# GpSimd's gamma powers and decay-mask steps between the fourth and the fifth root computation

## The diff under test

GpSimd issues the powers of gamma, the eight mask steps and the final copy after `a_norm(3)` and ahead of `a_norm(4)`, where before they came after `a_norm(7)`. On VectorE the two small operations that give GpSimd gamma itself (`gden`, `gpow[0]`) stand in slot 1 and no longer in slot 3. Nothing is added or removed.

```diff
--- before.py
+++ after.py
@@ -276,9 +276,6 @@
                 nc.gpsimd.tensor_tensor(mask[:, 0:T], mask[:, 0:T] if n else bits[:, BITS, :], factor[:, n % 2, :],
                                         ALU.mult).then_inc(mask_steps, 1)
 
-            for g in range(GROUPS):
-                a_norm(GROUPS + g)
-
             pool.wait_ge(gam, 2)
             for n in range(1, BITS):
                 if n > 1:
@@ -292,6 +289,9 @@
             pool.wait_ge(mask_steps, BITS)
             nc.gpsimd.tensor_copy(mask[:, T:MW], mask[:, 0:MW - T]).then_inc(mask_ready, 1)
 
+            for g in range(GROUPS):
+                a_norm(GROUPS + g)
+
             def rsqrt(n, i):
                 pool.wait_ge(mv_ready[n], i)
                 nc.gpsimd.tensor_tensor(bve[:, n, :], bmv[:, n, :, 1], epst[:], ALU.add).then_inc(ve_ready[n], 1)
@@ -516,6 +516,10 @@
                     a_normalise(g, g, ln1_ready)
                 if slot == 1:
                     a_stats_of(3, group(3), x_in[3], 16)
+                    dve.wait_ge(exp_scal, 1)
+                    nc.vector.tensor_scalar(gden[:], edec[:, 0:1], 1.0, None, ALU.add).then_inc(gam, 1)
+                    dve.wait_ge(gam, 1)
+                    nc.vector.reciprocal(gpow[:, 0:1], gden[:]).then_inc(gam, 1)
                 if slot == 2:
 
                     dve.wait_ge(win_in, 16)
@@ -532,12 +536,6 @@
                     nc.vector.tensor_tensor(lo[:].rearrange("p t n -> p (t n)"), raw[:, slot - 3, :],
                                             hi[:].rearrange("p t n -> p (t n)").bitcast(F32),
                                             ALU.subtract).then_inc(w_low, 1)
-                if slot == 3:
-
-                    dve.wait_ge(exp_scal, 1)
-                    nc.vector.tensor_scalar(gden[:], edec[:, 0:1], 1.0, None, ALU.add).then_inc(gam, 1)
-                    dve.wait_ge(gam, 1)
-                    nc.vector.reciprocal(gpow[:, 0:1], gden[:]).then_inc(gam, 1)
 
             nc.vector.memset(warm[:], 0.0).then_inc(warm_ready, 1)
             a_stats_of(0, group(0), x_in[0], 16)
```

## What the kernel has to compute

```python
x = x + attn_a(layernorm(x))        # softmax((xQ^T)(xK^T)^T / sqrt(128)) @ x VO, 8 sequences of 256 tokens
x = x + ffn(layernorm(x))           # 8 trees of 255 nodes, DEPTH 7: silu(logits) on the path taken, else 0, @ W_out^T
x = x + attn_b(layernorm(x))        # decayed linear attention: gamma = sigmoid(decay), weight gamma**(t-1-s) for s < t
x = x + ffn(layernorm(x))

def _layernorm(x, axis=-1, eps=1e-05):
    m = jnp.mean(x, axis=axis, keepdims=True)
    v = jnp.var(x, axis=axis, keepdims=True)
    return (x - m) / jnp.sqrt(v + eps)
...
    gamma = jax.nn.sigmoid(decay)
    log_gamma = jnp.log(gamma)
...
    diffs = jnp.maximum(p[:, None] - 1 - p[None, :], 0)
    causal = (p[:, None] > p[None, :]).astype(jnp.float32)
    M = jnp.exp(diffs * log_gamma) * causal
```

## The kernel as it stood

| | |
|---|---|
| median of 3 runs | 281.97 us (280.75 to 283.06) |
| profiled execution | 280.67 us, span 278.9 us |
| busy, share of the span | PE 96%, DVE 71%, ACT 65%, POOL 20% |
| granted TensorE clock, mean | 0.999 |
| chain that ended last | PE 79%, POOL 9%, DVE 5% |
| PE busy, 28 to 36 us | 6.73 of 8.00 us |
| PE busy, 36 to 60 us | 23.88 of 24.00 us |
| first FFN matmul (L773) | 35.64 us |
| load of `bits` | issued at 3.9 us, 10.3 us to landing |
| `factor` (L271), 8 times | 914 / 928 / 1895 ns (shortest, median, longest) |
| `mask` (L276), 128x256 product | 0.68 to 1.43 us |
| `win_lo`, `wout_lo` (L532) on DVE | 2.26 us each, at 19.03 and 24.87 us |

### One profiled run, no edit

How to read it: one execution, slowest core, us unless ns; L and a number is a source line. 1 busy time by engine, 2 the same in 40 slices (tenths; PEclk the granted TensorE clock), 3 DMA queues, 4 the chain that set the end, 5 groups by cost and what they waited for, 6 DMA issues and landing times.

```text
span 278.9 us, 3888 instructions
## 1 busy us (share of the span) xinstructions
PE 267.0 (96%) x1223; PEld 198.1 (71%) x1240; DVE 198.9 (71%) x397; ACT 180.9 (65%) x273; POOL 56.7 (20%) x72
## 2 busy tenths in 40 slices
PE   7899899999969999999999999999999999999995
PEld 2568687777758767787678767787677777777773
DVE  4987787987856689847976679747865566566663
ACT  2398577776745666657665666747677777767681
POOL 4400113089970031302140031302100000000000
PEclk9999999999999999999999999999999999999999
DMA  7800000000000000000000000000010010001001
GB/s 221 374 0 4 0 0 2 0 0 0 1 4 0 0 0 0 0 0 0 2 0 0 0 0 0 0 0 0 0 38 1 0 37 1 0 0 40 0 0 38
DMA packets 5194, 5.31 MB, mean 19 GB/s; under 512 B 384, under 2 KB 4672, under 8 KB 4928
## 3 DMA queue, kind: packets, MB, share of 16 engines
q1 hardware_dynamic: 4672, 4.78, 5.0%
q10 hardware_dynamic: 512, 0.40, 0.5%
HBM read 4.14 MB, written 1.05 MB: 19 GB/s over the span
## 4 chain that ended last, share of the span: by engine, by line
PE 79%; POOL 9%; DVE 5%; issue 2%; DMA 2%; ACT 1%; SPq 0%; DVEq 0%; POOLq 0%
PE ps L805 28%; PE ps L773 10%; PE ps L774 9%; PE ps L775 9%; PE ps L801 9%; POOL factor L271 4%; PE ps L685 4%; POOL mask L276 3%; PE ps L711 2%; DMA xs<-in_x 2%; DVE stats L455 2%; PE ps L858 1%; PE ps L849 1%; PE ps L841 1%; POOL rstd L264 1%
## 5 line engine op out<-in xcount | busy, mean ns | idle before, releaser
L392 ACT ACTIVATE act_buf<-ps,col_sb 128x512 f32<-128x512 f32 x128 | 81.2, 686 | 50.2 <-PE ps L801 30.8
L562 DVE TENSOR_TENSOR al<-act_buf,ah 128x1024 fp32r<-128x1024 f32 x63 | 80.1, 1272 | 19.1 <-ACT ah L404 19.1
L556 DVE TENSOR_SCALAR dec<-ps,col_sb 127x512 bf16<-127x512 f32 x64 | 47.9, 748 | 31.2 <-PE ps L775 29.1
L404 ACT CAST ah<-act_buf 128x1024 fp32r<-128x1024 f32 x63 | 66.0, 1048 | 2.0
L773 PE MATMUL ps<-xh,win_lo 128*128 (+1 forms) x128 | 62.5, 488 | 0.1
L805 PE MATMUL ps<-ah,wout_lo 128*128 128x512 f32 x128 | 52.3, 409 | 0.0
L774 PE MATMUL ps<-xl,win_hi 128*128 (+1 forms) x128 | 50.7, 396 | 0.0
L805 PE MATMUL ps<-ah,wout_hi 128*128 128x512 f32 x128 | 50.4, 394 | 0.0
L775 PE MATMUL ps<-xh,win_hi 128*128 (+1 forms) x128 | 50.4, 393 | 0.0
L805 PE MATMUL ps<-al,wout_hi 128*128 128x512 f32 x128 | 40.3, 394 | 0.0
L801 PE MATMUL ps<-dec,penalty 128*128 128x512 bf16 x111 | 34.8, 383 | 1.3
(11 more groups left out here) (99 smaller groups left out, 275.5 us busy)
## 6 DMA issues: line engine op xcount, KB each, us to landing
xs<-in_x SPq DMA_DIRECT2D x4, 256.0 KB, 4.9
act_buf<-in_w_in SPq DMA_DIRECT2D x1, 1024.0 KB, 7.5
act_buf<-in_w_out SPq DMA_DIRECT2D x1, 1024.0 KB, 9.4
out_tokens<-xs SPq DMA_DIRECT2D x3, 256.0 KB, 2.3
bits<-in_bits_c SPq DMA_DIRECT2D x1, 576.0 KB, 10.3
sq_sb<-in_squares ACTq DMA_DIRECT2D x1, 256.0 KB, 4.5
out_tokens<-xs SPq DMA_DIRECT2D x2, 128.0 KB, 1.9
qk_sb<-in_q_k ACTq DMA_DIRECT2D x1, 64.0 KB, 3.6
```

Source lines behind the costliest of these rows:

```text
L392: nc.scalar.activation(act_buf[:, a, j, :], ps[2 * pair + j][:], ACT.Silu, bias=bias[:, 2 * t + j:2 * t + j + 1]).then_inc(acts_ready, 1)
L404: nc.scalar.copy(ah[:, a, :, :], act_buf[:, a, :, :]).then_inc(high_ready, 1)
L556: nc.vector.tensor_scalar(dec[0:INNER, t % DBUF, :], ps[2 * (t % PAIRS)][0:INNER, :], bias[0:INNER, 2 * t:2 * t + 1], 0.0, ALU.add, ALU.is ...
L562: nc.vector.tensor_tensor(al[:, a, :, :], act_buf[:, a, :, :], ah[:, a, :, :].bitcast(F32), ALU.subtract).then_inc(low_ready, 1)
```

## Timing with the edit

The edit cost 1.5% of the run time.

The changed kernel takes 286.0 us (median of 4 runs, 285.58 to 286.24) against 281.36 us before (4 runs, 280.45 to 283.06). The ratio is 1.0153, with a 95% interval of 1.0116 to 1.0191: slower by about 1.5%. The profiled execution took 286.24 us, with a span of 284.4 us against 278.9 before. The ratios of the experiments are taken against 14 further runs of the kernel before (280.46 to 283.44 us, median 282.3); a fifteenth, of 446.19 us at a mean clock of 0.559, was in a slow state and is left out.

A forecast was written before the change was run, and what follows sets the result against it. TensorE was taken to set the pace without gaps from about 36 us. A late root costing 5.4 us, less 2.04 us returned, left a balance of 3.4 us; with 1 us for the clock, 286.3 us, range 283.3 to 289.0 us.

The forecast's parts named there:

- The gap that grows: TensorE's wait before the transposes of group 0: the moved block ends near 35 us, making the fifth root late, +5.4 us.
- the gap that closes: TensorE's wait before transposing `r` in the first decayed attention: with the mask built earlier it vanishes, returning 2.04 us.
- The rival: Moved block on GpSimd takes about 17 us, fifth root under 2 us late, about 281.5 us; held less likely (within 1%: 0.23).
- The clock: TensorE's attention work after the gap at 30 us: clock may fall to 1.2 GHz, charged 1 us as an estimate.

## Looking back

### Why the prediction was right in its total, and where its terms were off

The main cause of the slowdown is that GpSimd works through its orders in sequence, and the moved block was longer than the idle time it was put into: 20.94 us of powers, mask steps and copy (14.19 to 35.13 us) into a slot of 15.37 us. The fifth inverse root, for which the transposes of group 0 and behind them the first FFN round wait, came 5.57 us later than before the change, and TensorE's wait in front of these transposes grew from 1.27 to 6.59 us. With only four of the eight steps ahead of that root the block fitted, the wait was 1.29 us, and the kernel took 279.32 us, 0.7% less than before the change, instead of 286.0.

- **The gap that grows.** The prediction had the moved block end near 35 us and charged 5.4 us for the late root (its own rows give 20.93 - 15.37 = 5.56 us). The root began 5.57 us late and the transposes 5.60 us. TensorE's gap grew by only 5.32 us, because TensorE reached it some 0.28 us later. This step held. Nothing won the lateness back by shortening a wait, apart from the gap that closes, below: the one wait of TensorE that the trace shows after it, 0.5 us, is in the kernel before too.
- **No shorter block.** The rival was that the block would run in about 17 us, as part of its old length was waiting on VectorE. It took 20.94 us against 20.93 before. That it would be held up in the head as well was foreseen; that the two lengths are the same is chance, as other operations were stretched. Before, three `factor` operations took 1.9 us instead of 0.93 and two mask products 1.20 and 1.43 us. After the change two mask products took 2.68 and 2.69 us instead of 0.73, in the time in which VectorE ran the two subtractions of 2.26 us that split the weights. The Trainium skill ("SBUF — State Buffer", Who interferes with whom) has VectorE and GpSimd share a pair of SBUF ports under an exclusive lock; the trace agrees: the first of these products, begun at 19.93 us, ended 0.59 us after the subtraction's end at 22.02 us.
- **The clock.** The prediction charged 1 us as an estimate for a fall of TensorE's clock to 1.2 GHz after the gap. This is the term that was mis-sized: the granted clock went to 0.50 at 35 to 36 us and was back at 1.00 by 43 us, and the attention work in between took 6.55 us instead of 4.35: 2.20 us. With 24 matmuls on idle data in the gap the clock stayed at 1.00, that work took 4.35 us and the kernel 284.14 us. The Trainium skill ("TensorE: Matmul & The Clock Gate", Part 1: The HAM clock gate) has the two levels and activity as what releases the higher one; the run with the filled gap agrees, as the same late root then cost 1.9 us less.
- **The gap that closes.** The prediction gave back 2.04 us for TensorE's wait in front of the first decayed attention, as that root would no longer stand behind the mask. In the two profiled executions that wait is gone, so this step held there. Over all runs it may be worth more: with four of the eight steps moved, which closed this wait too, the median was 3.0 us below that of 14 runs of the kernel before (279.32 against 282.3), though the transposes of group 0 came 0.53 us later in the profiles. The row of 2.04 us comes from an execution at a mean clock of 0.999, and only 2 of those 14 runs had such a clock. That the clock falls behind this wait in the others, so that the term was too small, is likely but not shown. It would explain why the medians before and after the change differ by 4.64 us and the profiled spans by 5.5 us.

That the forecast of 286.3 us is this near the measured 286.0 us is thus partly luck. The term of the clock was 1.2 us too small, and the term of the gap that closes, with the opposite sign, was probably too small as well. The forecast also starts from a median of 281.97 us in 3 runs, where 4 runs gave 281.36 and the 14 later ones 282.3.

### What to carry to other kernels

Before work is moved into idle time of an in-order engine, measure the slot from the end of the last order to the start of the next, and the block with the waits that it will meet there; move only as many steps as fit. A wait of TensorE that grows by a few microseconds has a second price when the clock falls behind it, so a gap that cannot be closed can be worth filling (here 1.9 us). A term read from one profiled execution should be set against the spread of times and mean clocks of the other runs.

### What the runs showed that was not expected

A wait of 2.04 us on TensorE had two outcomes. In the profile of the kernel before, the granted clock stayed at 1.00 behind it; in the kernel before with GpSimd held up by memsets, the clock fell to 1.2 GHz behind a wait of the same length, at the same transposes, and the next stretch took 3.88 instead of 2.43 us. The time of the kernel before, which has this wait, goes with the mean granted clock of a run. In 14 runs:

| mean granted clock | runs | time, us |
|---|---|---|
| 0.999 to 1.000 | 2 | 280.46, 280.69 |
| 0.993 to 0.994 | 6 | 281.06 to 282.45 |
| 0.988 | 6 | 282.46 to 283.44 |

With four mask steps moved, and the wait gone, 8 of 10 runs had a mean clock of 0.998 or more (278.98 to 279.58 us); the other two, at 0.993 and 0.986, took 281.58 and 281.77. With the gap filled by matmuls on idle data, and the wait gone as well, it was 0.999 or more in 5 of 6 runs. That the clock of the kernel before falls at this wait in the runs that were not traced is likely from this, but only argued. It can also fall elsewhere: with the memsets it was 0.50 from 10 to 12 us, before the first of them. Nor does the mean clock alone fix the time: of the changed kernel, two runs at 0.981 (285.81 and 286.19 us) took no longer than two at 0.987 and 0.988 (285.58 and 286.24 us).

The other surprise is how much GpSimd can hold up VectorE: beside back-to-back memsets (1.80 us each in the median, the longest 2.76), operations on VectorE that take 0.17, 1.11 and 1.22 us alone took 1.15, 3.09 and 2.90 us. Beside the mask steps only small ones were stretched (one from 0.17 to 0.69 us). The head of the changed kernel lost 0.28 us up to the fifth variance (29.38 instead of 29.10 us), and nearly all of that came from the two small operations moved into slot 1: the reduction behind them began at 13.01 instead of 12.74 us, before GpSimd had begun the powers at 14.19.
